# Spacing the row transfers of a routed layer by the gate products of its first tiles

**Profiler page.** The page is one execution under the profiler, slowest core; times in us unless marked ns, Lnnn a source line. Parts: engine busy times, 40 slices in busy tenths (PEclk is TensorE's granted clock), DMA queues, the critical chain, the costliest instruction groups (busy, mean ns, idle before and its releaser), DMA issues.

```text
span 841.2 us, 13616 instructions
## 1 busy us (share of the span) xinstructions
PE 689.5 (82%) x3513; PEld 510.8 (61%) x3513; DVE 601.4 (71%) x1535; ACT 414.8 (49%) x1286; POOL 660.6 (79%) x814
## 2 busy tenths in 40 slices
PE   3556979889899999999999985976864878799990
PEld 1223646557566575565665654765763778799990
DVE  2049999999999999999999999899621523233330
ACT  4453555555645656457556564142231244455551
POOL 0588989999999999999999999997646335565564
PEclk9898989999999999999999998788687889999995
DMA  4531323423342334323433233045442345556630
GB/s 113 167 103 51 91 79 100 117 76 90 94 129 80 95 87 119 94 79 94 119 102 87 77 101 102 4 140 198 157 132 84 136 169 185 194 200 226 213 127 14
DMA packets 135918, 97.27 MB, mean 116 GB/s; under 512 B 95631, under 2 KB 110226, under 8 KB 135715
## 3 DMA queue, kind: packets, MB, share of 16 engines
q1 hardware_dynamic: 130514, 87.66, 34.6%
q0 software_dynamic: 4320, 8.43, 3.1%
q10 hardware_dynamic: 1008, 0.31, 0.2%
HBM read 39.80 MB, written 31.43 MB: 85 GB/s over the span
## 4 chain that ended last, share of the span: by engine, by line
DVE 41%; PE 23%; POOL 15%; issue 8%; ACT 5%; another core or an unknown queue 4%; DMA 2%; SPq 1%; DVEq 0%; POOLq 0%; ACTq 0%
PE banks L427 9%; DVE banks L1555 8%; DVE upd L1545 7%; PE banks L863 6%; DVE banks L1531 6%; DVE prod L1515 5%; DVE banks L1541 4%; DVE mix L1535 4%; POOL q_prod L1113 4%; PE banks L440 3%; DVE upd L1526 3%; POOL u L1113 3%; POOL solve L1113 2%; POOL u_tmp L1113 1%
## 5 line engine op out<-in xcount | busy, mean ns | idle before, releaser
L1113 POOL TENSOR_TENSOR q_prod<-s_keep,q_gam 128x512 f32<-128x512 f32 x128 | 139.7, 1095 | 12.3 <-ACT s_keep L897 11.7
L648 PE MATMUL banks<-q_prod,ident 128*128 128x256 f32 x496 | 117.2, 391 | 22.4 <-POOL q_prod L1113 22.4
L897 ACT ACTIVATE s_keep<-banks 128x128 f32<-128x128 f32 x128 | 49.8, 389 | 169.2 <-DVE upd L1545 165.2
L537 DVE TENSOR_TENSOR hid<-banks,silu 128x384 f32<-128x384 f32 x71 | 39.6, 558 | 125.5 <-issue 55.2
L427 PE MATMUL banks<-xs_t,w_tile 128*128 128x128 f32 x852 | 114.1, 285 | 16.7 <-ACT xs_t L457 8.7
L648 PEld LDWEIGHTS banks<-q_prod,ident 128*128 128x128 f32 x496 | 94.5, 195 | 46.7 <-POOL q_prod L1113 33.5
L427 PEld LDWEIGHTS banks<-xs_t,w_tile 128*128 128x128 f32 x852 | 105.3, 198 | 22.8 <-ACT xs_t L457 12.3
L1555 DVE TENSOR_REDUCE banks<-upd 128x128 f32<-128x640 f32 x127 | 105.1, 828 | 7.2
L863 PE MATMUL banks<-kkqk,ident 128*128 128x320 f32 x256 | 90.6, 518 | 19.2 <-POOL kkqk L1113 14.4
L1531 DVE TENSOR_REDUCE banks<-prod 128x64 f32<-128x576 f32 x128 | 93.8, 732 | 0.0
L635 PE MATMUL banks<-x_ct,w_proj 128*128 128x512 f32 x160 | 80.0, 632 | 14.9 <-DVE no_token L1753 11.1
(11 more groups left out here) (175 smaller groups left out, 1499.2 us busy)
## 6 DMA issues: line engine op xcount, KB each, us to landing
w_tile<-gate_up_we SPq DMA_DIRECT2D x71, 352.0 KB
xs<-x_sorted SPq DMA_DIRECT2D x71, 64.5 KB, 1.7
x_ct<-in_x_ct SPq DMA_DIRECT2D x16, 256.0 KB, 2.8
out<-beta SPq DMA_DIRECT2D x16, 256.0 KB, 2.6
out<-v_s SPq DMA_DIRECT2D x16, 256.0 KB, 2.6
b_h<-out SPq DMA_DIRECT2D x16, 256.0 KB, 3.0
v_h<-out SPq DMA_DIRECT2D x16, 256.0 KB, 3.2
q_dram<-kq_s SPq DMA_DIRECT2D x16, 256.0 KB, 3.7
```

What stands on the lines that cost most here:

```text
L648: i = mm(out, ident[:, :], q_prod[m][:, :, d, :], start=(m == 0 and d == 0), stop=(d == DH - 1), skip_group_check=True)
L1113: b.step(label, win, lambda: tt(out, x, y, op))
```

**Timings so far.**

| what | value |
|---|---|
| time, median of 3 | 842.63 us |
| the profiled execution: time, span | 843.02 us, 841.2 us |
| busy: PE, DVE, ACT, POOL | 82%, 71%, 49%, 79% |
| POOL line 339, the transfers into `x_sorted` | x64, 978 ns each |
| PE busy in 636 to 652 us (16 us) | 4.66 us, granted clock 0.87 to 0.50 |
| PE busy in 760 to 820 us (60 us) | 58.90 us, granted clock 1.00 |
| row load `xs<-x_sorted`, issue to landing | 1.7 us (median) |
| the chain that ended last, 599.48 to 613.5 us | 7.07 us "issue", then 6.91 us "another core or an unknown queue" |
| the same, 633.22 and 642.58 us | 8.28 us and 7.37 us "another core or an unknown queue" |

**Reference program.**

```
q, k, v, gate = x @ W.T (four weights);  beta = sigmoid(x @ Wb.T)
alpha = exp(-exp(A_log) * softplus(x @ Wa.T + dt_bias))
q, k normalised for each head
for each time step:                      # one 8 x 8 state S for each head
    S = S * alpha
    S = S + outer(k, (v - k S) * beta)
    y = q S
x = layernorm(x + (rmsnorm(y) * norm_w * silu(gate)) @ Wo.T + bo)
e = argmax(x @ router_w.T)               # one expert for each token
x = layernorm(x + (silu(x @ gate_w[e].T) * (x @ up_w[e].T)) @ down_w[e].T)
```

**Patch.** In GpSimd's last stretch eight transfers instead of ten stand ahead of `context`. The other 30 are issued one by one: the k-th of them (k from 1, transfer 33 + k) waits first, for k up to 15, for VectorE's gate product `hid` of tile k of the first part (the semaphore `s_hid`). The last 15 transfers (49 to 63) have no such wait. The root `ln_r` stands ahead of the third of the 30 instead of the fifth. The number of transfers and what they move stay.

```diff
             if b.tail:
                 w0 = SORTED[w - 1] + 13
                 q_times_s(p, NCH - 1)
-                sort_to(w0, w0 + 10)
+                sort_to(w0, w0 + 8)
                 context(p)
-                sort_to(w0 + 10, w0 + 14)
-                b.wait(act, "ln_ln", p)
-                mul("ln_r", p, rstd[:, :], rstd[:, :], minus_half[:, :].to_broadcast([P, TW]), ALU.pow)
-                for win in range((w0 + 14) // TW, NW):
-                    sort_to(max(w0 + 14, win * TW), (win + 1) * TW)
+                for m in range(w0 + 8, NT):
+                    tile = m - (w0 + 8) + 1
+                    if tile == 3:
+                        b.wait(act, "ln_ln", p)
+                        mul("ln_r", p, rstd[:, :], rstd[:, :], minus_half[:, :].to_broadcast([P, TW]), ALU.pow)
+                    if tile < TA - 1 and not b.dry:
+                        after(b.eng, s_hid, tile)
+                    sort_to(m, m + 1)
                 return
```

**After the run.** Run time stayed within half a per cent, down by 0.43%.

The changed kernel takes 839.39 us (median of 26 runs, 836.08 to 843.84) against 843.10 us (median of 26) for the kernel before in the same comparison: a ratio of 0.9957, 95% interval 0.9946 to 0.9969. It is 3.7 us faster; 4 to 5 us slower were forecast.

The account below looks back on a forecast made before the run. The second part, TensorE nearly full from 690 us, was taken to set the end; savings of about 15 plus perhaps 2.5 us would be lost awaiting late transfers, moving its start 4 to 5 us later: 847 us, range 841 to 858.

Parts of the forecast that it names:

- The hold-up and its cure: Between tiles 4 and 5: unpaused GpSimd transfers hold up what other engines need to issue; spacing them saves about 15 us.
- The gain given back behind tile 15: Transfer 48 waits for tile 15, 15 more follow, 20.2 us in all; second part starts 4 to 5 us later.
- The size of the first part's gain: Tiles 4 and 5 at 3 to 4 us apart; tile 15's gate product ends near 664 us instead of 681.6.
- the sum: The prediction's addition: about 15 us from spacing, perhaps 2.5 from two transfers fewer, then the wait for late transfers.
- The way from the last transfer to the second part: After transfers end near 684.5 us: root of 2.47 us, then 3.3 us to tile 17's transpose, near 690.5 us.
- The way to a faster kernel that was named (838.5 us): Tiles 5 to 15 all at 2.1 us, tile 15 ending near 655 us; faster by over 0.3% had chance 0.16.
- this head start: Earlier transfer run: two transfers fewer, at 1.26 us each, save perhaps 2.5 us.

**Why the prediction was wrong.**

Forecast was a time 4 to 5 us longer: the first 17 expert tiles would gain 15 us from spacing the transfers, and 2.5 us from two transfers fewer in the run ahead of the context product. The second part, the other 54 tiles, whose rows are loaded when all 64 transfers have landed, would then wait for the fifteen transfers behind tile 15, and start 4 to 5 us later than before. Measured is a time 3.7 us shorter (839.39 against 843.10 us). Two steps failed: GpSimd's root for the scale of the first outputs was put in the way of the second part and was not in it, and the first part's gain was put too small.

- **The hold-up and its cure: right.** A run of transfers without a pause holds up TensorE, ScalarE and VectorE. (That it takes from them what they need in order to issue, as the prediction read it, is not shown.) With the waits, tiles 4 and 5 are 1.8 us apart instead of 18.6. Without the waits, in the changed order, the hold-up is back (26.9 us for two tiles) and the time is that of before (ratio 1.0019). With a GpSimd product of 1.05 us between transfers instead of the waits it is gone as well (836.35 us).
- **The gain given back behind tile 15: right.** TensorE waits 23.66 us there for rows that need the last transfer. With that run put off by eight GpSimd products of 8.86 us in all, the time rose by some 9.8 us.
- **The size of the first part's gain: too small.** Tile 15 was expected to end near 664 us, and ended at 660.7. Tiles 4 and 5 came 1.8 us apart and not 3 to 4, and tile 4 itself came 4.3 us sooner than before (629.98 against 634.25 us), where the sum had 2.5 us. As transfer 48 hangs on tile 15, the last transfer ended at 680.9 and not at 684.5 us: 3.6 us of the error.
- **The way from the last transfer to the second part: wrong.** The sum put GpSimd's root of the first outputs (2.47 us) and the 3.3 us that had followed it before ahead of the transpose of tile 17. The transpose needs only the landed rows: their load was issued at 682.54 us, while the root still ran (to 683.36 us). The transpose came 3.5 us after the last transfer's end, not 5.8 to 6.0. Before, the last transfer had been issued at 665.42 us, and the load went out at 683.94 us behind SyncE's weight loads, not because the root had ended (682.81 us). The chain that ended last in the kernel before:

```profile
683.16 0.49 SPq L375
683.94 1.96 DMA xs<-x_sorted
686.14 0.47 PE banks L419
```

  Only ScalarE's copy behind the transpose waits for the root, and it came (685.75 us) before TensorE had use for it (688.71 us); the gate product of tile 16 follows the transpose by 3.1 us in both kernels. That is the other 2.5 us; together 690.5 us became 684.4. The timeline of ACT in the changed kernel shows the eight outputs that wait for the root, and the copy behind them:

```profile
683.40 2.44 ACT L485 ACTIVATE rows_out<-res,rstd 128x128 f32<-128x128 f32 x8 [23.49 <-POOL rstd L513]
685.75 0.25 ACT L457 ACTIVATE xs_t<-banks 128x128 f32<-128x128 f32 x1
```

- **The way to a faster kernel that was named (838.5 us): near in time by luck, not in its reason.** It had tiles 5 to 15 run 2.1 us apart. They took 28.4 us (631.76 to 660.15), as before (28.2); tiles 8, 9 and 10 each come 3.5 to 4.2 us after the one ahead of them, with or without the hold-up.

The main cause of the shorter time is that the first expert tile starts sooner, and that this survives. Two transfers fewer in the run ahead of the context product bring the first gate product 2.9 us sooner after the run's start (16.86 against 19.77 us). What they take away is a hold-up at the end of that run: the sums that release ScalarE's `y_rms` end 10.3 to 11.1 us after the run's start in all eight traces, and `y_rms` starts 3.7 and 4.1 us behind them with ten transfers in the run (two traces), 0.8 to 1.1 us with eight (six traces). With the waits kept and ten transfers put back ahead, the first gate product comes after 19.60 us, and the time is that of before (ratio 0.9998 against 0.9957). With eight ahead and no waits the 2.8 us are lost again in the hold-up (ratio 1.0019). So the waits alone bring nothing, since the first part's 18.9 us come back as 19.1 us of waiting, and the shorter run alone brings nothing. With the waits the way from the first tile to the second part takes about as long with eight transfers ahead (67.4 us) as with ten (68.1), so the head start arrives. The forecast had this head start, with 2.5 us; what turned its sign were the two steps named above.

The head start, less what is lost behind it, accounts for 2.7 us of the profiled spans' difference. Another 1.7 us lies in the second part (155.06 to 153.32 us), which varied from 152.7 to 155.1 us among the traces, and is not explained. The forecast had let the end move with the second part's start, taking TensorE for nearly full from 690 us on; before the change it was busy for 33.5 of the 40 us from 700 to 740 us. Nor is it settled through what the transfers hold up the other engines. Bandwidth is not it (14.9% of the DMA engines' time), nor is a busy GpSimd (with a product between the transfers it hardly paused, and there was no hold-up). By the Trainium skill ("Runtime: NRT & Kernel Launch", section "Instruction fetch mechanics") each engine refills its instructions in blocks through a DMA queue of its own. A late refill would be one candidate. No block landed from 640 to 652 us before, and two did after, but that may as well be an effect of the engines' standing still. TensorE's router products, besides, came one by one, 1.4 to 2.1 us apart, and not all at once behind a block. A run that separates these was not made.

**What to carry to other kernels.**

Transfers that GpSimd issues back to back can hold up the other compute engines while the DMA engines are mostly idle (14.9% busy here); some 2.4 us between issues was enough here, whatever fills the gap. When transfers are tied to a consumer's progress, look at what waits for the last of them: the remainder behind the last tie (15 x 1.26 us here) went straight onto the path. (With two transfers for each gate product, and so none left behind the last, the kernel took 834.25 us, ratio 0.9911.) Follow that wait instruction by instruction to the one that needs it, and do not take what stood between two events before for a dependency.

**What was not expected of the hardware.**

The hold-up can set in late and end late. With waits for the first eight gate products alone, and so a free run from 642.47 us on, the engines still worked normally to 648.8 us, and came free at 675 us, some 4 us after the last transfer. With products between the first transfers and a free run from 655.76 us on, the gate product at 658.14 us already came 3.8 us after the one ahead of it instead of 2.1. Where four to six transfers stood in a row, a step from tile to tile took 3 to 5 us more; with a run of 23, two tiles that are otherwise 1.8 us apart came 26.2 us apart. TensorE's granted clock fell to 0.50 in the hold-up (PE busy 2.69 of 12 us), the lower of its two levels (1.2 of 2.4 GHz), and stayed at 1.00 in the same stretch with the transfers spaced (8.77 of 12 us).
